# Six places instead of four in two rings of a decoder layer's expert half

## The chip, the core and the metric

One core of a Trainium2 chip runs the whole program. The metric is device time in microseconds (us), the median of several executions. TensorE is PE in the rows, VectorE DVE, ScalarE ACT, GpSimd POOL; SP is the engine that only issues DMAs and waits.

## The reference

Sixteen blocks of 128 tokens, 256 wide, go through one decoder layer: a latent self-attention, a grouped cross-attention to a context, and a mixture of 32 experts. Each has a layer norm ahead and a residual. The second half of the kernel is the mixture:

```python
probs = softmax(x @ gate_weight.T)
top_vals, top_idx = top_k(probs, 8)
# keep the leading experts until 0.8 of their sum, renormalise -> combine [tokens, 32]
for w_gu, w_d, ce in (gate_up_proj, down_proj, combine.T):
    g, u = split(x @ w_gu.T, 2)          # 96 + 96
    out += silu(g) * u @ w_d.T * ce[:, None]
return x + out
```

At most seven experts of a token count, since the eighth can only come after 0.8 of the sum.

## The kernel before, in words

**First half.** Sixteen token blocks pass through attention and gating in an order written out by hand (`ORDER`). Each token's normalised row, with its expert weights, list of targets and token number (297 floats, pitch 304), is scattered seven times into `rows` in HBM, once per chosen expert, so that each expert owns whole blocks of 128 rows. Weights and constants are loaded by SP at the start, under semaphores of their own.

**Second half.** 144 blocks of rows, in 72 pairs. For pair q:

- SP (lines 309 to 329) reads the two block numbers from a table and issues two loads of 148.5 KB into `xblk[q % FEED]` (L323). From q = 4 on it first waits until pair q-4 has been transposed (`XT`), its weights read (`w`) and its targets read (`dst`). Between loads, from q = 4 to 24, it issues a store of padding rows (`pads`, L237), the first after a wait for their table (`lists`, 3). Block loads from q = 26 on also wait for all padding stores and all row scatters. From q = 55 on some loads are followed by a store of a finished token block to the output (`store`, L299), which waits for its sums.
- TensorE (loop at line 346), in iteration q: transposes of pair q+2 (`T_`, L1262), first gate product of q+1 (L1311), transposes of the gated values of q (L1327), second gate product of q+1, down products of q (L1337).
- ScalarE: copies of the transposes (`xt`), tanh (L581), copy of the gated transposes (`hts`), copy of the outputs to `yb[q % FEED]` (`yc`, L593), which from q = 4 on waits until the scatter of pair q-4 has landed (`stored`). In iterations 44 to 71 (`FETCH`) it also issues fourteen fetches of 896 KB, each the seven expert outputs of a token block (L604).
- VectorE, in iteration q: `meta(q+1)` (weights, targets, `dst`; L934 to L945), which waits for the scatter of pair q-7; `ab(q+1)` (gating; L950, L956); three iterations after a fetch its first sums (L962, L964), four after it the others and the residual (L971 to L975).
- POOL scatters the two output blocks of a pair to `parts` in HBM (L441).

Two rings therefore have `FEED` = 4 places: block loads (`xblk`, four slices of `pool_a`) and expert outputs (`yb`, three slices of `PT` and the spent `wq_sb`). The ring of targets has `NDST` = 8.

Of the kernel before, what the change touches and what calls it, by code (L numbers as in the profile page):

```python
# [5 lines left out]
NB, P, D = 16, 128, 256  # L6
KC = D // P
NE, NI, TOP = 32, 96, 8
# [29 lines left out]
DONE = [(max(NA + NE, SENT * (last + 1) + NE) + 1) // 2 for last in EPOCH]  # L38
FETCH = {**{44 + 2 * b: b for b in range(6)}, **{57 + 2 * b: 6 + b for b in range(5)}, **{67 + 2 * b: 11 + b for b in range(3)}}
LATE = (2, 4)  # L40
FEED = 4
NDST = 8
PAUSE_FROM = 13

# [32 lines left out]
def decoder_kernel(nc, x, xT, ctxT, maskT, wgu, wd, gateT, wtokv, wcompT, woutresT, wc2l, wqkv, gb, bout, bo,  # L77
# [4 lines left out]
    with ExitStack() as ctx:  # L82
# [45 lines left out]
        l_cent, l_sum = spare[0][0:DL, :], one()[0:DL, :]  # L128
        l_comp, l_c2l = o_nat[0][0:DL, 0:DC], o_nat[0][0:DL, DC:2 * DC]
        x2 = sb("x2", [P, NB, D])  # L130
        ctx_sb = two("ctx_sb", [P, KC, P])
        mcol = sb("mcol", [P, NB], i32)
        padcol = sb("padcol", [P, NB])
        LN = ("ln1", "lnc", "ln2", "ln3")
# [44 lines left out]
        tbl_f, mine = sb("tbl_f", [P, NBLK]), sb("mine", [P, NBLK])  # L179
        pad = sb("pad", [P, PITCH])  # L180
        pause = sb("pause", [P, 320])
        xblk = [pool_a[:, n * 2 * PITCH:(n + 1) * 2 * PITCH].rearrange("p (j d) -> p j d", j=2) for n in range(FEED)]
        flat, room = PT[:, :, :, :].rearrange("p s h n -> p (s h n)"), iter(range(0, 4096, 2 * NI))

        def shared(n):
# [4 lines left out]
        wjnk, wsl = con[:, 3 * P:3 * P + 4 * NE].rearrange("p (a e) -> p a e", a=4), two("wsl", [P, 2])  # L190
        th, av, hv = ([u.rearrange("p (j n) -> p j n", j=2) for u in shared(2 * NI)] for _ in range(3))
        xTb = [flat[:, at:at + 2 * D].rearrange("p (j d) -> p j d", j=2) for at in (1536, 2048)]
        yb = [flat[:, at:at + 2 * D].rearrange("p (j d) -> p j d", j=2) for at in (2560, 3072, 3584)] + [wq_sb[:, :, :]]
        hTb = [VC[0:NI, n, 0:2, :] for n in range(2)]
        spent = wgu_sb[:, :, :, :].rearrange("p k e n -> p (k e n)")
        NFIN = 5
# [11 lines left out]
        def ring_bank(use, b):  # L208
            return RING[TURN[use, b] % NRING]

        PER = dict(Q2=2, qT=2, mx=6, rmax=6, s=6, e=6, pv=2, vc=2, vt=2, rdx=2, on=2, cu=4, gu=2, keep=2, mr1=2, e8=2, fsum=4)
        names = ("wsum w_tok w_first w_kv w_small w_more w_con wgu wd mcol setup_v setup_g setup_p folded zw "
                 "cen mv1 xeps c mvc rsc chat chatT chT qkv rc rsn qk v_sb qkT qkT_sb "
# [4 lines left out]
                 "tab snap grp cums pick lists "  # L218
# [29 lines left out]
        @block.sync  # L248
        def _(sp):

            def small(name, *loads):
                for dst, src in loads:
                    sp.dma_start(dst, src).then_inc(S[name], 16)

            def ldx_both(b):
                sp.dma_start(xin[b % 2][:, :], x[b]).then_inc(S["x_in"][b % 2], 16)
                sp.dma_start(xinT[b % 2].rearrange("p (k n) -> p k n", k=KC), xT[b]).then_inc(S["xT_in"][b % 2], 16)

            def ldx(b):
                if b >= 2:  # L260
                    sp.wait_ge(S["x1"], nth("x1", b - 2))
                if b != 1:
                    ldx_both(b)
                if b == 0:
                    small("w_first", (con[:, :], con1))
                    small("w_small", (l_outres, woutresT), (l_c2l, wc2l), (gb_sb[:, :], gb))
                    sp.wait_ge(S["zw"], 2)
                    small("w_small", (wqkv_sb[0:DC, :], wqkv), (wback[DC:DC + 1, :], bout))

            def ldc(b):  # L270
                if b >= 2:
                    sp.wait_ge(S["kv"], nth("kv", b - 2))
                sp.dma_start(ctx_sb[b % 2][:, :, :], ctxT[b]).then_inc(S["ctx_in"][b % 2], 16)
                if b == 0:
                    small("w_kv", (wkv_sb[:, :, :], wkv))
                    ldx_both(1)
                    small("mcol", (mcol[:, :], maskT))
                    small("w_more", (wq_sb[:, :, :], wq), (wo_sb[:, :, :], wo), (gate_sb[:, :, :], gateT))
                    small("w_con", (bo_sb[:, :], bo))
                    small("w_con", (cob[:, :], con2))  # L280

            def w(n):
                def f(_):
                    if n < 8:
                        k, e = n // 4, n % 4 * 8
                        small("wgu", (wgu_sb[:, k, e:e + 8, :], wgu[:, k, e:e + 8, :]))
                    else:
                        e = (n - 8) * 16
                        small("wd", (wd_sb[:, e:e + 16, :], wd[:, e:e + 16, :]))
                return f  # L290

            def n3(b):
                if b == 1:
                    sp.wait_ge(S["pad"], 2)
                    sp.dma_start(rows[NE * REG * P:, :], pad[:, :]).then_inc(S["dummy"], 16)

            def store(b):
                sp.wait_ge(S["fadd"], nth("fadd", b))
                sp.dma_start(out[b], total[b % 4]).then_inc(S["out"][b % 4], 16)  # L299

            schedule("SP", {"ldx": ldx, "ldc": ldc, "n3": n3, **{f"w{n}": w(n) for n in range(10)}})

            sp.wait_ge(S["lists"], 1)
            for p in range(2):
                sp.wait_ge(S["sc"][p], 16 * SENT * SEEN // 2)
            sp.wait_ge(S["x1b"], NB)
            sp.wait_ge(S["x1nT"], NB)
            kept = []
            for q in range(NPAIR):
                if 2 * q == NA:  # L310
                    sp.wait_ge(S["lists"], 4)
                    sp.wait_ge(S["padded"], 16 * NE)
                    sp.wait_ge(S["dummy"], 16)
                    for p in range(2):
                        sp.wait_ge(S["sc"][p], 16 * SENT * NB // 2)
                if q >= FEED:
                    sp.wait_ge(S["XT"], nth("XT", q - FEED))
                    sp.wait_ge(S["w"], nth("w", q - FEED))
                    sp.wait_ge(S["dst"], nth("dst", q - FEED))
                for j in range(2):  # L320
                    at = NBLK + 2 * q + j
                    blk = sp.value_load(tbl_i[0:1, at:at + 1], min_val=0, max_val=NE * REG)  # L322
                    sp.dma_start(xblk[q % FEED][:, j, 0:ROW], rows[bass.ds(blk * P, P), 0:ROW]).then_inc(S["bl"][q % FEED], 16)  # L323
                if q == 4:
                    sp.wait_ge(S["lists"], 3)
                pads(sp, PADS_SP.get(q, ()))
                if q - 11 in FETCH:
                    store(FETCH[q - 11])
                    kept.append(FETCH[q - 11])
            for b in range(NB):  # L330
                if b not in kept:
                    store(b)
            for n in range(4):
                sp.wait_ge(S["out"][n], 16 * NB // 4)

        @block.gpsimd
        def _(pool):
# [64 lines left out]

            def r17(b):
                if b == 0:
                    pool.wait_ge(S["w_con"], 2 * 16)
                pool.wait_ge(S["x1"], nth("x1", b))
                gp.tensor_tensor(x2[:, b, :], x1[b % 2][:, :], bo_sb[:, :], ALU.add).then_inc(S["x1b"], 1)

# [2 lines left out]

            def xT(b):
                if b == 0:
                    pool.wait_ge(S["w_con"], 2 * 16)
                if b >= 2:
                    pool.wait_ge(S["sc"][b % 2], landed(b - 2, SENT))
                if b == 0:
                    gp.tensor_copy(pad[:, ROW - 1:ROW], tok8[:, NB:NB + 1]).then_inc(S["pad"], 1)
                gp.tensor_copy(rowb[b % 2][:, ROW - 1:ROW], tok8[:, b:b + 1]).then_inc(S["tokrow"], 1)
# [25 lines left out]
        def _(act):  # L445
# [11 lines left out]
            def mk(_):  # L457
                act.wait_ge(S["w_first"], 16)
                for p in range(2):
                    copy(Q2[p][CR:KR, :, :, :, :].rearrange("p f a h n -> p (f a h n)"), own8[CR:KR, 0:1].to_broadcast([1, 2 * HG * P])).then_inc(S["one"], 1)  # L460

            def r7(b):
                act.wait_ge(S["rsn"], nth("rsn", b))
# [159 lines left out]
        def _(dve):  # L623
# [28 lines left out]
                v.tensor_copy(causLr[H:P, :], causalT[H:P, H:P]).then_inc(S["setup_v"], 1)  # L652

            def mk(_):
                dve.wait_ge(S["mcol"], 16)
                v.tensor_scalar(padcol[:, :], mcol[:, :], 0.0, -BIG, ALU.is_equal, ALU.mult).then_inc(S["pc"], 1)

            def r1(b):
# [96 lines left out]

            def g1(b):
                if b == 0:
                    dve.wait_ge(S["w_con"], 2 * 16)
                    v.tensor_copy(strict16[:, :], strict).then_inc(S["setup_v"], 1)
                    v.tensor_copy(base16[:, :], base).then_inc(S["setup_v"], 1)  # L760
                dve.wait_ge(S["lg"], nth("lg", b))
# [239 lines left out]
        def _(pe):  # L1001
# [75 lines left out]
                halves(R_PS[b % 2], x1[b % 2]).then_inc(S["x1nT"], 1)  # L1077

            def wq_sums(_):
                pe.wait_ge(S["w_more"], 3 * 16)  # L1080
                pe.wait_ge(S["setup_g"], 26)
                for k in range(KC):
                    last = t.matmul(V_PS[:, 0:D], ones[:, :], wq_sb[:, k, :], start=k == 0, stop=k == KC - 1)
# [20 lines left out]
            def kv(b):  # L1104
                o = ring("kv", b)
                if b == 0:
                    pe.wait_ge(S["w_kv"], 16)
                pe.wait_ge(S["ctx_in"][b % 2], landed(b))
                for k in range(KC):
                    last = t.matmul(o[:, 0:2 * GD], ctx_sb[b % 2][:, k, :], wkv_sb[:, k, :], start=k == 0, stop=k == KC - 1)  # L1110
# [9 lines left out]
            def mx(u):  # L1120
# [5 lines left out]
                def f(b):  # L1126
                    o = ring(f"mx{u}", b)
                    if u == 0:
                        if b == 0:
                            pe.wait_ge(S["one"], 2)  # L1130
                        pe.wait_ge(S["KA"], nth("KA", b))
                        pe.wait_ge(S["Q2"], nth("Q2", b, 2))
                    keys = KA[b % 2][0:KR, HG * hf:HG * hf + HG, :]
# [300 lines left out]
```

## Time and profile before

| | us |
|---|---|
| three executions | 588.25, 590.1, 596.12 |
| median | 590.1 |
| the profiled execution | 588.72 |
| its span, first to last instruction | 586.9 |

Over the span TensorE is busy for 87%, VectorE for 66%, POOL for 58%, ScalarE for 57%; the mean granted clock of TensorE is 0.962 of full. The first half ends near 312 us, where the first block is transposed; the last pair's transposes start at 559.0, and some 20 us of scatter, fetch and sums follow. Rows of waits tell who waited (engine, tile, line) for whom, how long in all, how often, and the longest; the chain is followed back from the last instruction. Transposes of a pair are one row of four in the timeline of PE, so the distance of two such rows is an iteration.

### The profile page before, as it was taken

Reading aid. Unit: us, or ns where it says so; the run is one execution under the profiler, and the core shown is the slowest. Engines: PE = TensorE matmul, PEld = TensorE weight load, DVE = VectorE, ACT = ScalarE, POOL = GpSimd, SP = SyncE. Lnnn points to the kernel's source line nnn. Section 1 sums busy time; section 2 is a strip of 40 time slices with the busy share of each in tenths; the row PEclk is TensorE's granted clock in tenths of the full one; section 3 lists DMA queues with packets and bytes.
Section 4 is the critical chain, followed back from the end, with each engine's and each line's share of the span. In section 5 each row is a group of like instructions: output and inputs, shape, how many; then the busy total and the mean of one; then the engine's idle time right before and its main releaser. Section 6 shows DMA issues by size and latency. Waiting matters only on the chain.

```text
span 586.9 us, 13730 instructions
## 1 busy us (share of the span) xinstructions
PE 510.3 (87%) x3369; PEld 410.5 (70%) x3369; DVE 386.3 (66%) x1890; ACT 335.4 (57%) x837; POOL 337.5 (58%) x492
## 2 busy tenths in 40 slices
PE   4789999999999999999876989989999989898860
PEld 2567777777777777777545777768888877677740
DVE  4356887777788777777756544445555548787885
ACT  3476767677776767777432535555556545455530
POOL 4121366666766666676566776555666655555660
PEclk9999999999999999999975989999999989999985
DMA  6323327622222222211115788666546687988854
GB/s 207 134 83 98 125 102 242 189 91 82 102 81 88 80 92 81 93 68 62 75 75 154 246 255 255 205 207 198 163 127 182 187 287 233 300 258 268 278 182 173
DMA packets 52317, 94.04 MB, mean 160 GB/s; under 512 B 10022, under 2 KB 41422, under 8 KB 52050
## 3 DMA queue, kind: packets, MB, share of 16 engines
q1 hardware_dynamic: 36050, 44.70, 26.2%
q0 software_dynamic: 12288, 32.15, 14.5%
q10 hardware_dynamic: 3904, 16.31, 8.7%
q8 instruction: 32, 0.52, 0.4%
q14 instruction: 43, 0.35, 0.2%
HBM read 53.76 MB, written 43.54 MB: 166 GB/s over the span
## 4 chain that ended last, share of the span: by engine, by line
PE 53%; ACT 12%; DMA 10%; DVE 8%; issue 7%; SPq 5%; POOL 4%; ACTq 0%; POOLq 0%; DVEq 0%
PE bank L1311 10%; DMA pool_a<-rows 5%; PE bank L1337 5%; ACT KA L529 5%; PE bank L1163 5%; PE bank L1015 4%; PE bank L1170 4%; ACT Q L452 3%; PE bank L1135 3%; PE bank L1262 3%; PE bank L1185 3%; DMA parts<-PT,dst_all 2%; POOL rows L431 2%; SPq L322 2%; PE bank L1190 2%
## 5 line engine op out<-in xcount | busy, mean ns | idle before, releaser
L441 POOL DMA_INDIRECT parts<-PT,dst_all x108 | 109.4, 1013 | 68.4 <-ACT PT L452 41.7
L431 POOL DMA_INDIRECT rows<-rowb,idx x112 | 110.9, 990 | 50.3 <-DVE rowb L828 24.1
L1311 PE MATMUL bank<-wgu_sb,PT 128*128 x576 | 129.6, 349 | 7.1 <-issue 4.9
L1311 PEld LDWEIGHTS bank<-wgu_sb,PT 128*128 128x128 f32 x576 | 92.8, 195 | 24.5 <-issue 23.2
L452 ACT ACTIVATE PT<-bank 128x512 f32<-128x512 f32 (+1 forms) x158 | 77.4, 513 | 51.9 <-PE bank L1337 31.2
L950 DVE SCALAR_TENSOR_TENSOR PT<-PT,bank 128x192 f32<-128x192 f32 x72 | 25.5, 354 | 86.3 <-ACT PT L581 85.9
L1337 PE MATMUL bank<-wd_sb,VC 96*128 x288 | 75.8, 385 | 3.5 <-ACT VC L452 3.4
L452 ACT ACTIVATE VC<-bank 96x256 f32<-96x256 f32 (+1 forms) x104 | 46.4, 447 | 40.2 <-PE bank L1327 23.6
L541 ACT ACTIVATE PT<-bank 128x512 f32<-128x512 f32 x96 | 52.2, 599 | 15.4 <-PE bank L1170 15.4
L1337 PEld LDWEIGHTS bank<-wd_sb,VC 96*128 96x128 f32 x288 | 52.1, 192 | 10.6 <-issue 6.1
L1262 PE MATMUL bank<-con,pool_a 128*128 128x128 f32 x288 | 45.5, 281 | 9.0 <-DMA pool_a<-rows 8.9
L441 POOL DMA_INDIRECT parts<-wq_sb,dst_all x36 | 36.3, 1009 | 24.0 <-ACT wq_sb L452 16.3
L1262 PEld LDWEIGHTS bank<-con,pool_a 128*128 128x128 f32 x288 | 35.8, 144 | 20.4 <-DMA pool_a<-rows 14.8
L581 ACT ACTIVATE PT<-bank 128x192 f32<-128x192 f32 x72 | 23.8, 331 | 36.6 <-PE bank L1311 35.1
L726 DVE TENSOR_REDUCE NM<-bank 128x4 f32<-128x512 f32 x64 | 41.1, 685 | 4.6 <-PE bank L1136 4.6
L956 DVE SCALAR_TENSOR_TENSOR PT<-PT,wsl,bank 128x96 f32<-128x96 f32 x144 | 38.8, 312 | 2.6
L1163 PE MATMUL bank<-causTr,nident 128*128 128x512 f32 x64 | 27.3, 427 | 12.5 <-ACT Q L452 12.5
L529 ACT ACTIVATE KA<-bank,con 105x128 fp32r<-105x128 f32 x128 | 34.8, 383 | 5.4 <-PE bank L1117 5.4
L452 ACT ACTIVATE Q<-bank 96x512 fp32r<-96x512 f32 (+1 forms) x48 | 34.9, 727 | 4.8 <-PE bank L1150 3.4
L934 DVE SCALAR_TENSOR_TENSOR con<-cob,tbl_f,pool_a 128x32 f32<-128x32 f32 x144 | 30.2, 247 | 0.0
L392 POOL TENSOR_TENSOR qk<-rope_c,rope_s 128x64 f32<-128x64 f32 x16 | 5.1, 317 | 42.7 <-DVE rope_s L679 42.7
L452 ACT ACTIVATE pool_a<-bank 128x256 f32<-128x256 f32 x48 | 18.4, 384 | 19.2 <-PE bank L1010 18.4
(256 smaller groups left out, 1145.4 us busy)
## 6 DMA issues: line engine op xcount, KB each, us to landing
pool_a<-rows SPq DMA_DIRECT2D x144, 148.5 KB
wgu_sb<-wgu_d SPq DMA_DIRECT2D x8, 768.0 KB
pool_a<-parts ACTq DMA_DIRECT2D x5, 896.0 KB
KA<-parts ACTq DMA_DIRECT2D x5, 896.0 KB, 7.2
Q<-parts ACTq DMA_DIRECT2D x4, 896.0 KB
rows<-pad SPq DMA_DIRECT2D x23, 152.0 KB, 1.8
wd_sb<-wd_d SPq DMA_DIRECT2D x2, 1536.0 KB, 9.9
pool_a<-x_d SPq DMA_DIRECT2D x16, 128.0 KB, 2.1
```

The lines of the kernel that those rows point to most:

```text
L431: gp.indirect_dma_start(out=rows, out_offset=bass.IndirectOffsetOnAxis(ap=idx[b % 2][:, k:k + 1], axis=0), in_=rowb[b % 2][:, :], in_offse ...
L441: gp.indirect_dma_start(out=parts, out_offset=bass.IndirectOffsetOnAxis(ap=dst[q % NDST][:, j:j + 1], axis=0), in_=yb[q % FEED][:, j, :], ...
L452: return ac.activation(o, i, ACT.Copy)
L529: last = ac.activation(KA[b % 2][0:MR, g, :], o[0:MR, hf * P:(hf + 1) * P], ACT.Copy, scale=own8[0:MR, g:g + 1])
L541: ac.activation(PT[:, i, :, :].rearrange("p h n -> p (h n)"), ring_bank(f"s{i}", b)[:, :], ACT.Exp, scale=float(HD) ** -0.5).then_inc(S["e ...
L726: last = v.tensor_reduce(NM[:, 2 + pair, at:at + HG], scores.rearrange("p (g m) -> p g m", g=HG), AX, ALU.max, negate=True)
L934: last = v.scalar_tensor_tensor(wjnk[:, 2 * (q % 2) + j, :], iota_e, tbl_f[:, i:i + 1], xblk[q % FEED][:, j, D:D + NE], ALU.is_equal, ALU. ...
L956: last = v.scalar_tensor_tensor(hv[q % 2][:, j, :], av[q % 2][:, j, :], wsl[q % 2][:, j:j + 1], halves[:, j, NI:2 * NI], ALU.mult, ALU.mult)
L1163: t.matmul(o[:, :].rearrange("p (a n) -> p a n", n=H), nident[:, :], later.unsqueeze(1).to_broadcast([P, 2 * HG, H]), start=True, stop=False)
L1262: last = t.transpose(XT_PS[q % 2][:, j * D + k * P:j * D + (k + 1) * P], xblk[q % FEED][:, j, k * P:(k + 1) * P], ident)
L1311: last = t.matmul(GU_PS[q % 2][:, j * 2 * NI:(j + 1) * 2 * NI], xTb[q % 2][:, j, k * P:(k + 1) * P], wgu_sb[:, k, one_of(expert[i]), :].sq ...
L1337: last = t.matmul(Y_PS[q % 2][:, j * D:(j + 1) * D], hTb[q % 2][:, j, :], wd_sb[:, one_of(expert[2 * q + j]), :].squeeze(1), start=True, s ...
```

## The change

`FEED` becomes 6. Places 4 and 5 of the load ring lie in the two `qN` tiles of the first half; places 4 and 5 of the output ring are the context tile (its two halves become one tensor, `ctx_all`) and a new tile. SP waits ahead of load 4 for the last use of `qN`. Four semaphores fall away to make room for the four new ones: loads of the first half share semaphores, so that some waits there become waits for all loads of a group. With `FEED` also change, by their formulas, the waits of load q (for pair q-6), of `yc` (for the scatter of pair q-6), and of the first fetch of an epoch (for the last six scatters instead of four).

```diff
-FEED = 4
+FEED = 6
-        ctx_sb = two("ctx_sb", [P, KC, P])
+        ctx_all = sb("ctx_all", [P, 2 * D])
+        ctx_sb = [ctx_all[:, p * D:(p + 1) * D].rearrange("p (k n) -> p k n", k=KC) for p in range(2)]
-        xblk = [pool_a[:, n * 2 * PITCH:(n + 1) * 2 * PITCH].rearrange("p (j d) -> p j d", j=2) for n in range(FEED)]
+        xblk = [u.rearrange("p (j d) -> p j d", j=2) for u in [pool_a[:, n * 2 * PITCH:(n + 1) * 2 * PITCH] for n in range(4)]
+                + [u[:, :, :, :].rearrange("p a t c -> p (a t c)")[:, 0:2 * PITCH].bitcast(f32) for u in qN]]
-        yb = [flat[:, at:at + 2 * D].rearrange("p (j d) -> p j d", j=2) for at in (2560, 3072, 3584)] + [wq_sb[:, :, :]]
+        yb = [flat[:, at:at + 2 * D].rearrange("p (j d) -> p j d", j=2) for at in (2560, 3072, 3584)] + [wq_sb[:, :, :], ctx_all[:, :].rearrange("p (j d) -> p j d", j=2), sb("yb5", [P, 2, D])[:, :, :]]
...
-                    small("mcol", (mcol[:, :], maskT))
+                    small("w_kv", (mcol[:, :], maskT))
-                    small("w_con", (bo_sb[:, :], bo))
-                    small("w_con", (cob[:, :], con2))
+                    small("w_more", (bo_sb[:, :], bo))
+                    small("w_more", (cob[:, :], con2))
...
                 if 2 * q == NA:
                     sp.wait_ge(S["lists"], 4)
-                    sp.wait_ge(S["padded"], 16 * NE)
-                    sp.wait_ge(S["dummy"], 16)
+                    sp.wait_ge(S["padded"], 16 * (NE + 1))
                     for p in range(2):
                         sp.wait_ge(S["sc"][p], 16 * SENT * NB // 2)
+                if q == 4:
+                    sp.wait_ge(S["qT"], nth("qT", NB - 1, 2))
                 if q >= FEED:
                     sp.wait_ge(S["XT"], nth("XT", q - FEED))
...
             def wq_sums(_):
-                pe.wait_ge(S["w_more"], 3 * 16)
+                pe.wait_ge(S["w_more"], 5 * 16)
...
             def kv(b):
                 if b == 0:
-                    pe.wait_ge(S["w_kv"], 16)
+                    pe.wait_ge(S["w_kv"], 2 * 16)
...
                     if u == 0:
-                        if b == 0:
-                            pe.wait_ge(S["one"], 2)
                         pe.wait_ge(S["KA"], nth("KA", b))
                         pe.wait_ge(S["Q2"], nth("Q2", b, 2))
```

## Rows read from the trace of the kernel before

**Rows 1.** Windows: busy per engine, granted clock, DMA share, GB/s.

```profile
325.88:399.64 73.76, 66.89 (x365) 54.42 (x365) 36.25 (x252) 36.14 (x81) 47.00 (x51) 0.98 0.75 231
407.39:465.15 57.76, 57.76 (x344) 50.30 (x342) 32.17 (x229) 34.15 (x76) 37.02 (x39) 1.00 0.58 165
465.15:513.38 48.23, 42.95 (x236) 35.56 (x234) 31.94 (x177) 23.90 (x52) 27.28 (x27) 0.96 0.83 266
513.38:559.01 45.63, 41.65 (x236) 34.28 (x235) 36.77 (x187) 23.79 (x52) 27.98 (x26) 1.00 0.84 272
530.00:540.00 10.00, 8.23 (x49) 6.65 (x48) 7.43 (x33) 5.05 (x11) 4.98 (x6) 1.00 0.94 322
```

**Rows 2.** Timeline, PE: start, us, line, count [idle before].

```profile
478.99 0.66 PE L1262 MATMUL bank<-con,pool_a 128*128 128x128 f32 x4 [1.45 <-DMA pool_a<-rows]
...
513.38 0.60 PE L1262 MATMUL bank<-con,pool_a 128*128 128x128 f32 x4
...
559.01 0.60 PE L1262 MATMUL bank<-con,pool_a 128*128 128x128 f32 x4
```

**Rows 3.** Line 1262, 465.15 to 559.1: PE idle before it, us, times.

```profile
  DMA pool_a<-rows: 14.8, 13
```

**Rows 4.** Waits of SP, 465.15 to 559.01: us, times, longest.

```profile
SPq L319 <- DVE dst_all L945: 22.5, 18, 5.2
```

**Rows 5.** Waits of SP, 320 to 400.

```profile
SPq L319 <- DVE dst_all L945: 2.9, 1, 2.9
```

**Rows 6.** Waits of ACT, 330 to 587.

```profile
ACT PT L452 <- DMA parts<-PT,dst_all: 3.5, 2, 2.9
```

**Rows 7.** Chain that ended last: start, us, piece.

```profile
290.81 1.02 ACT Q L452
...
390.39 3.21 DMA pool_a<-rows
...
499.93 0.17 DVE dst_all L945
...
502.01 7.77 DMA pool_a<-rows
```

**Rows 8.** Timeline, SP, around the loads of blocks.

```profile
308.96 8.14 SPq L323 DMA_DIRECT2D pool_a<-rows  x8
...
321.05 1.45 SPq L323 DMA_DIRECT2D pool_a<-rows  x2
...
325.88 0.36 SPq L323 DMA_DIRECT2D pool_a<-rows  x1
...
396.10 1.49 SPq L323 DMA_DIRECT2D pool_a<-rows  x2
```

**Rows 9.** Timeline, DVE.

```profile
319.92 0.18 DVE L980 CAST tbl_i<-bank 128x32 int32<-128x32 f32 x1
...
484.23 0.69 DVE L962 TENSOR_TENSOR NM<-pool_a 128x512 f32<-128x512 f32 x1
...
488.78 0.25 DVE L934 SCALAR_TENSOR_TENSOR con<-cob,tbl_f,pool_a 128x32 f32<-128x32 f32 x1
...
495.05 0.24 DVE L934 SCALAR_TENSOR_TENSOR con<-cob,tbl_f,pool_a 128x32 f32<-128x32 f32 x1
```

**Rows 10.** Timeline, ACT.

```profile
471.57 0.34 ACTq L604 DMA_DIRECT2D pool_a<-parts  x1
```

**Rows 11.** Page, part 6: DMA issues, count, KB, us to landing.

```profile
KA<-parts ACTq DMA_DIRECT2D x5, 896.0 KB, 7.2
```

**Rows 12.** Timeline, SP, at the start.

```profile
6.67 0.43 SPq L253 DMA_DIRECT2D mcol<-maskT_d  x1
...
9.05 0.43 SPq L253 DMA_DIRECT2D cob<-con_d  x1
```

**Rows 13.** Timeline, PE, at the start.

```profile
11.93 1.06 PE L1110 MATMUL bank<-wkv_sb,ctx_sb 128*128 128x128 f32 x4
...
19.38 1.91 PE L1083 MATMUL bank<-wq_sb,ones 128*128 128x256 f32 x4
```

More of the change, by code:

```diff
@@ L211, in decoder_kernel @@
         PER = dict(Q2=2, qT=2, mx=6, rmax=6, s=6, e=6, pv=2, vc=2, vt=2, rdx=2, on=2, cu=4, gu=2, keep=2, mr1=2, e8=2, fsum=4)
-        names = ("wsum w_tok w_first w_kv w_small w_more w_con wgu wd mcol setup_v setup_g setup_p folded zw "
+        names = ("wsum w_tok w_first w_kv w_small w_more wgu wd setup_v setup_g setup_p folded zw "
                  "cen mv1 xeps c mvc rsc chat chatT chT qkv rc rsn qk v_sb qkT qkT_sb "
                  "ss smax p rden pT pT_sb oT oT_sb o1 x1 mv2 rs2 x1b x1nT x1nT_sb q qh ql qT Q2 "
[1 row of a table removed]
[1 row of a table added]
                  "mx rmax cT Q3c s e pv vc vt rdx on oT2 oT2_sb wo x2 ve mv3 rs3 x2n "
@@ L294, in n3 @@
                     sp.wait_ge(S["pad"], 2)
-                    sp.dma_start(rows[NE * REG * P:, :], pad[:, :]).then_inc(S["dummy"], 16)
+                    sp.dma_start(rows[NE * REG * P:, :], pad[:, :]).then_inc(S["padded"], 16)
             def store(b):
@@ L404, in r17 @@
                 if b == 0:
-                    pool.wait_ge(S["w_con"], 2 * 16)
+                    pool.wait_ge(S["w_more"], 5 * 16)
                 pool.wait_ge(S["x1"], nth("x1", b))
@@ L413, in xT @@
                 if b == 0:
-                    pool.wait_ge(S["w_con"], 2 * 16)
+                    pool.wait_ge(S["w_more"], 5 * 16)
                 if b >= 2:
@@ L459, in mk @@
                 for p in range(2):
-                    copy(Q2[p][CR:KR, :, :, :, :].rearrange("p f a h n -> p (f a h n)"), own8[CR:KR, 0:1].to_broadcast([1, 2 * HG * P])).then_inc(S["one"], 1)
+                    copy(Q2[p][CR:KR, :, :, :, :].rearrange("p f a h n -> p (f a h n)"), own8[CR:KR, 0:1].to_broadcast([1, 2 * HG * P]))
             def r7(b):
@@ L654, in mk @@
             def mk(_):
-                dve.wait_ge(S["mcol"], 16)
+                dve.wait_ge(S["w_kv"], 2 * 16)
                 v.tensor_scalar(padcol[:, :], mcol[:, :], 0.0, -BIG, ALU.is_equal, ALU.mult).then_inc(S["pc"], 1)
@@ L757, in g1 @@
                 if b == 0:
-                    dve.wait_ge(S["w_con"], 2 * 16)
+                    dve.wait_ge(S["w_more"], 5 * 16)
                     v.tensor_copy(strict16[:, :], strict).then_inc(S["setup_v"], 1)
```

2 rows, old and new, of the table names are left out of this document.

## The prediction

> **What bounds the kernel now.** The change touches only the second half, the loop over 72 pairs of expert blocks, so I read that half in stretches, then who makes TensorE wait in each, then what that waits for.
>
> First the table of stretches [rows 1]. From the transposes of pair 26 to those of pair 45 (407.39 to 465.15, 19 iterations) TensorE is busy for all 57.76 us: 57.76 / 19 = 3.04 us an iteration is what TensorE needs. Before that, from 325.88 to 399.64, it is busy for 66.89 of 73.76 us. After it come two stretches of 13 iterations each: 465.15 to 513.38 (48.23 us, 3.71 each) and 513.38 to 559.01 (45.63 us, 3.51 each); the starts of pairs 58 and 71 are in the TensorE timeline [rows 2]. At 3.04 either would take 39.5 us, so the two lose 8.7 + 6.1 = 14.8 us. They hold the fetches of finished token blocks, 896 KB each, and their DMA share is 0.83 and 0.84 against 0.58 in the quiet stretch.
>
> Then who is late. In these 26 iterations TensorE and its weight loads sat idle ahead of the block transposes for 14.8 us, 13 times, each time until a block load had landed [rows 3]; one such stop is at 478.99. (That figure adds two overlapping engines, so it is a sign, not the price.) TensorE's mean granted clock in the first stretch is 0.96: after the stop it runs for a while at the lower level, 1.2 GHz, and that loss is inside the 8.7 us.
>
> Then why the loads are late. SP, which issues them, waits 22.5 us in the same stretch, 18 times, for `dst` of the pair that held the buffer before [rows 4]. The chain shows one turn: `dst` ready at 500.10, the second load issued at 502.01 and landed 7.77 us later, when TensorE had been waiting for it [rows 7]. In a calmer place a load lands in 3.21 us. With four places load q+4 waits for `dst` of q, which VectorE makes in its iteration q-1, while TensorE needs that block in iteration q+2: three iterations, 9.1 us. The turn above needs (502.01 - 500.10) + 7.77 = 9.7 us, so it stops TensorE in the fetch stretches and not in the quiet one.
>
> The loss from 325.88 to 399.64 is another matter. There SP issues two loads and one padding store a pair. From load 5 to load 24 it takes (396.10 - 325.88) / 19 = 3.70 us a pair [rows 8], over TensorE's 3.04, and between 320 and 400 its one long wait is 2.9 us, at the start [rows 5]. SP is simply busy; more places don't make it faster.
>
> **The change, part by part.**
>
> *Ring of loads, fetch stretches.* Load q now waits for pair q-6, which gives five iterations, 15.2 us at 3.04, to the 9.7 us of the worst turn: 5.5 us over. I take the load waits of both stretches away, and ask what is late next. Two things are.
> VectorE: in fetch iterations it adds three or two sums to its work. One iteration of each kind follow one another without idle from 488.78 to 495.05 [rows 9], so it needs 6.27 / 2 = 3.135 us an iteration, just over TensorE's 3.04. Floor: 13 x 3.135 = 40.8 us a stretch (I charge it for all 13, though one or two have no sums).
> DMA: its busy time is 0.83 x 48.23 = 40.0 us and 0.84 x 45.63 = 38.3 us. The fullest 10 us that I found stand at 0.94 [rows 1]. At that share the same work takes 42.6 and 40.8 us.
> The later of the two sets each stretch: 42.6 and 40.8. Gain 48.2 - 42.6 = 5.6 and 45.6 - 40.8 = 4.8, together 10.4 us. Bounds: nothing (the DMA engines give no more than today) and 14.8 us (all goes back to 3.04).
> By the Trainium skill, "DMA: Bandwidth & Descriptors", section Specifications, HBM gives a core about 358 GB/s; by that figure the 12.8 MB of the first stretch (266 GB/s x 48.23 us) would pass in some 36 us, DMA would bind nowhere, VectorE would set both stretches and the sum would come out near 574. No row of this trace shows a whole stretch at that rate (the fullest 10 us moved 322 GB/s), so the 0.94 stands in my sum.
>
> *Ring of loads, start.* Load 4 no longer waits for `dst` of pair 0. Loads 0 to 3 are eight issues in 8.14 us, 1.11 apart, the last at 316.8 [rows 8], so load 4 is out by 319.4. Before, its two issues stood from 321.05 to 322.50. But SP's program then waits for the table of padding rows, which VectorE writes at 319.92 to 320.10 [rows 9]. SP turns to the first padding store at about 320.2, where it did at 322.5: 2.3 us earlier. From there it keeps its own pace to load 24, and TensorE follows the loads. Gain 2.3 us; bounds nothing and the whole 2.9 us of that wait [rows 5]. The new wait on `qT` ahead of load 4 is for the first half's last query transpose; ScalarE copies its result at 290.81 [rows 7], 18 us before load 0 is issued. Behind it on SP stand all later loads, but it has been met: nothing.
>
> *Ring of expert outputs.* ScalarE's output copy now waits for the scatter of pair q-6 instead of q-4. That wait costs ScalarE 3.5 us in all, in two places, 2.9 us at most [rows 6], the large one near pair 4, where SP's pace overtakes it within a few pairs. Gain on the path nothing; that is also the lower bound, the upper is 3.5 us. The fetch of an epoch's first block now waits for six scatters instead of four, of which the last is the same: nothing.
>
> *Stores of results on SP.* They stand behind load q in the same places. The sums they wait for are made in VectorE's iteration q-7, and with six places the load behind each waits for that iteration's successor anyway. So they hold back no load further: nothing; were the cover gone, each of the 8 stores in the loop would delay a load by at most one VectorE iteration, 3.1 us.
>
> *Merged semaphores, first half.* TensorE's first key product now also waits for the mask, issued at 6.67 and needed at 11.93; the query sums also for the last constants, issued at 9.05 and needed at 19.38 [rows 12, 13]. That leaves 5.3 and 10.3 us for loads of which the slowest in these rows took 7.77 in the fullest stretch and 3.21 in a calm one. Nothing; if the mask took 7.77, 2.5 us once. The wait that is dropped ahead of the score products is met through the query semaphore of the same engine: nothing.
>
> **Sum.** The profiled execution took 588.7 us (span 586.9 and 1.8 around it), 0.2% under the median of 590.1. 588.7 - 10.4 - 2.3 = 576.0 us.
>
> **Rivals.**
>
> *DMA does not give more.* The loads come early, but as the engines already work at 0.83 they push the fetches and scatters back, and the stretches shrink by half or less. For: windows at 0.94 hold TensorE stops too. Against: 0.94 is reached while the deep waits of SP leave gaps. Time: 588.7 - 2.3 - 5.2 = 581.2, from 580 to 586.
>
> *Nothing else is late.* TensorE returns to 3.04 or VectorE's 3.135 everywhere. For: VectorE is busy in only 31.94 of 48.23 us [rows 1]. Against: the DMA share would have to be 40.0 / 40.8 = 0.98 on average in the first stretch. Time: 588.7 - 2.3 - 7.4 - 4.8 = 574.2 by VectorE, 588.7 - 2.3 - 14.8 = 571.6 by TensorE.
>
> *The ring does not limit.* SP's issue pace is the limit everywhere, and 588 stays. For: it is so up to pair 24. Against: SP's 22.5 us of waiting afterwards. Time 586.4 (the start alone) to 588.7.
>
> *Slower: the fetches come too late.* VectorE takes a fetch into its sums in order, ahead of the next pair's `dst` and gate product. The fetch issued at 471.57 is summed at 484.23, 12.7 us later [rows 9, 10], of which 3.5 us are TensorE's stops; without them VectorE asks 9.2 us after the issue, and a fetch lands after 7.2 us in the middle [rows 11]. More loads in flight take DMA time from it. Each us beyond 9.2 costs 14 fetches 14 us: at 10.1 us the gain is gone, at 10.9 the kernel takes 600. Against: it needs fetches half as slow again while the DMA work as a whole fits.
> The Trainium skill, "DMA: Bandwidth & Descriptors", section Queues, rings and completion order, says that each DMA engine takes turns between the queues that have work, a packet from each. By that rule a longer queue of loads gets a turn more often but never more than its turn, which speaks for this rival's mechanism and against its size.
>
> **Chances.** Forecast 0.52 (its own range 573 to 580), DMA does not give more 0.23, nothing else late 0.12, ring does not limit 0.08, slower 0.05. From 571 to 585 no more than 2 in 10 is left out. Faster by over 2% means under about 577 (2% is also about what a measurement of this kernel can tell from no change): all of *nothing else is late* and some seven tenths of the forecast's, 0.48. Slower by over 2%: 0.04. The rest 0.48.
>
> **What would show it.** Right: the wait of the block transposes for loads in the two fetch stretches falls from 14.8 to under 4 us; 13 iterations take about 42.6 and 40.8; DMA share there rises to 0.9 and over; VectorE's idle time shrinks; load 5 is issued near 323.6 and loads keep 3.70 us a pair up to 24; the clock stays at 1.00 in the first fetch stretch. Wrong: stops of the same length with a share of 0.83 (the ring was not the limit), or VectorE idle ahead of its fetch sums (the slower case).

## The result, and the profile after

| | before | after |
|---|---|---|
| median of ten executions each, us | 589.44 | 575.76 |
| lowest to highest | 585.21 to 596.12 | 573.05 to 577.85 |
| profiled execution, us (span) | 588.72 (586.9) | 575.39 (573.6) |

The ratio is 0.977, 95% interval 0.973 to 0.980: 2.3% faster, with an interval that just reaches 2%. Lines of the second half stand one to three later than before: the block transposes are L1263, the gate product L1312, the loads L326, the padding stores L238 and L239.

The table of stretches answers to [rows 1]: first transposes to those of pair 45, then 45 to 58, 58 to 71, and the fullest 10 us found.

```profile
312.39:463.88 151.49, 143.86 (x801) 120.80 (x802) 80.24 (x568) 78.54 (x174) 98.21 (x109) 0.96 0.69 207
463.88:504.83 40.95, 39.75 (x235) 34.43 (x234) 31.93 (x177) 23.48 (x52) 26.83 (x26) 1.00 0.91 299
504.83:545.69 40.86, 39.97 (x236) 34.39 (x235) 36.84 (x187) 23.47 (x52) 28.00 (x27) 1.00 0.89 290
472.25:482.25 10.00, 9.85 (x59) 8.50 (x58) 6.56 (x39) 5.72 (x13) 6.41 (x7) 1.00 0.99 347
```

The stretch ahead of pair 45 took 152.70 us before, so it gave 1.2 us; the first fetch stretch gave 48.23 - 40.95 = 7.3, the second 45.63 - 40.86 = 4.8. Together 13.3, which is the whole difference of the spans. TensorE's clock, 0.96 in the first fetch stretch before, is 1.00 in both.

Who waits in the two fetch stretches (463.88 to 545.69): first the waits of TensorE, then of SP, then of VectorE.

```profile
PE bank L1312 <- issue: 1.6, 4, 0.5
```

```profile
SPq L322 <- DVE dst_all L948: 10.3, 18, 2.1
SPq L301 <- DVE wo_sb L978: 9.0, 2, 5.7
```

```profile
DVE PT L953 <- ACT PT L584: 11.0, 12, 1.5
```

TensorE no longer waits for any load there (14.8 us, 13 times in [rows 3]). SP's wait for `dst` fell from 22.5 to 10.3 us [rows 4]; neither it nor the 9.0 us ahead of two output stores made a load late. VectorE's wait for the tanh was 23.2 us in 17 waits before and is 11.0. What is left of TensorE's waiting is 1.6 us of "issue", a time in which it waited for nothing that the profile names.

SP around the first loads, which answers to [rows 8], with its waits from 312 to 400:

```profile
308.94 8.19 SPq L326 DMA_DIRECT2D pool_a<-rows  x8
317.96 1.45 SPq L326 DMA_DIRECT2D qN<-rows  x2
321.42 1.70 SPq L239 DMA_DIRECT2D rows<-pad  x2
324.05 1.50 SPq L326 DMA_DIRECT2D qN<-rows  x2
...
395.25 1.67 SPq L326 DMA_DIRECT2D pool_a<-rows  x2
```

```profile
SPq L238 <- DVE tbl_i L983: 1.3, 1, 1.3
```

Load 4 goes out at 317.96 instead of 321.05, then SP stands 1.3 us for the padding table, and load 5 goes out at 324.05 instead of 325.88. From there to load 24 it is (395.25 - 324.05) / 19 = 3.75 us a pair; it was 3.70.

The fetches, on ScalarE's queue and in VectorE's sums:

```profile
502.00 0.33 ACTq L607 DMA_DIRECT2D Q<-parts  x1
```

```profile
511.63 0.68 DVE L965 TENSOR_TENSOR NM<-Q 128x512 f32<-128x512 f32 x1
```

VectorE sums this fetch 9.6 us after its issue, where the row of before had 12.7 [rows 9, 10], and does not wait for it.

### The profile page after: what moved, and what is told of

It is laid out like the page before. It is cut to its first block, busy times and chain, and to the rows that moved or that the text cites. A ratio compares the mean times of both kernels' runs of the same rounds, so it can differ in the third digit from the quotient of the medians.

```text
span 573.6 us, 13729 instructions
## 1 busy us (share of the span) xinstructions
PE 503.8 (88%) x3369; PEld 408.6 (71%) x3369; DVE 386.9 (67%) x1890; ACT 334.3 (58%) x837; POOL 337.4 (59%) x492
## 3 DMA queue, kind: packets, MB, share of 16 engines
q0 software_dynamic: 12288, 32.15, 14.8%
## 4 chain that ended last, share of the span: by engine, by line
PE 64%; ACT 12%; DVE 6%; issue 6%; SPq 5%; DMA 4%; POOL 2%; ACTq 0%; POOLq 0%; DVEq 0%
PE bank L1312 15%; PE bank L1338 9%; ACT KA L532 5%; PE bank L1263 5%; PE bank L1164 4%; PE bank L1018 4%; PE bank L1171 4%; PE bank L1136 3%; ACT Q L455 3%; PE bank L1186 3%; PE bank L1328 2%; PE bank L1191 2%; SPq L325 2%; PE bank L1013 2%; DMA pool_a<-rows 2%
## 5 line engine op out<-in xcount | busy, mean ns | idle before, releaser
L1312 PE MATMUL bank<-wgu_sb,PT 128*128 x576 | 127.9, 346 | 6.1 <-issue 4.9
L1312 PEld LDWEIGHTS bank<-wgu_sb,PT 128*128 128x128 f32 x576 | 92.2, 193 | 22.8 <-issue 21.8
L444 POOL DMA_INDIRECT parts<-PT,dst_all x72 | 73.6, 1022 | 40.7 <-ACT PT L455 19.6
L455 ACT ACTIVATE PT<-bank 128x512 f32<-128x512 f32 (+1 forms) x140 | 67.4, 501 | 34.6 <-PE bank L1338 20.7
L1263 PE MATMUL bank<-con,pool_a 128*128 128x128 f32 x192 | 30.6, 283 | 3.9 <-DMA pool_a<-rows 3.9
L444 POOL DMA_INDIRECT parts<-ctx_all,dst_all x24 | 24.4, 1017 | 14.2 <-ACT ctx_all L455 9.9
L444 POOL DMA_INDIRECT parts<-wq_sb,dst_all x24 | 24.2, 1008 | 12.8 <-ACT wq_sb L455 6.8
L1263 PEld LDWEIGHTS bank<-con,pool_a 128*128 128x128 f32 x192 | 24.7, 147 | 9.8 <-DMA pool_a<-rows 5.5
L444 POOL DMA_INDIRECT parts<-yb,dst_all x24 | 24.1, 1003 | 12.6 <-ACT yb L455 7.2
L395 POOL TENSOR_TENSOR qk<-rope_c,rope_s 128x64 f32<-128x64 f32 x16 | 5.1, 318 | 42.3 <-DVE rope_s L682 42.3
```

The source lines that it names most:

```text
L444: gp.indirect_dma_start(out=parts, out_offset=bass.IndirectOffsetOnAxis(ap=dst[q % NDST][:, j:j + 1], axis=0), in_=yb[q % FEED][:, j, :], ...
L455: return ac.activation(o, i, ACT.Copy)
L1263: last = t.transpose(XT_PS[q % 2][:, j * D + k * P:j * D + (k + 1) * P], xblk[q % FEED][:, j, k * P:(k + 1) * P], ident)
L1312: last = t.matmul(GU_PS[q % 2][:, j * 2 * NI:(j + 1) * 2 * NI], xTb[q % 2][:, j, k * P:(k + 1) * P], wgu_sb[:, k, one_of(expert[i]), :].sq ...
```

## The experiments

The measure beside the time is the TensorE timeline of each profiled run: from the first transposes to those of pair 45 (the start), from 45 to 58 (stretch 1) and from 58 to 71 (stretch 2). "Six" and "four" are the places of the load ring.

| run | load ring | median us | ratio to before, 95% | start | stretch 1 | stretch 2 |
|---|---|---|---|---|---|---|
| before | four | 589.4 | | 152.7 | 48.2 | 45.6 |
| after | six | 575.8 | 0.973 to 0.980 | 151.5 | 41.0 | 40.9 |
| in6_out4 | six | 575.3 | 0.971 to 0.980 | 151.1 | 40.3 | 41.6 |
| in4_out6 | four | 590.3 | 0.998 to 1.005 | 152.1 | 47.9 | 47.4 |
| in5_out6 | five | 576.9 | 0.971 to 0.982 | 152.1 | 43.0 | 41.7 |
| less_sums | six | 574.8 | 0.954 to 0.991 | 150.7 | 40.6 | 40.8 |
| small_fetch | six | 570.1 | 0.947 to 0.982 | 150.7 | 39.7 | 39.8 |
| small_fetch_four | four | 574.2 | 0.954 to 0.989 | 154.1 | 39.9 | 41.5 |
| early_sums | six | 578.8 | 0.962 to 0.996 | 150.1 | 43.3 | 43.0 |
| first_table_wait | six | 578.2 | 0.978 to 0.983 | 153.6 | 40.5 | 41.4 |
| pads_to_act | six | 573.2 | 0.968 to 0.977 | 148.0 | 41.6 | 40.9 |
| four_pads_to_act | four | 586.4 | 0.993 to 0.999 | 149.4 | 47.0 | 45.3 |
| early_regs | six | 574.7 | 0.971 to 0.978 | 150.8 | 43.0 | 41.3 |
| pads_to_act_regs | six | 572.4 | 0.969 to 0.974 | 148.2 | 41.4 | 42.3 |

The stretches are of one profile each. Kernels that do the same work in them differ by up to 1.3 us in one with six places (after, in6_out4, first_table_wait, pads_to_act) and by up to 2.1 with four (before, in4_out6, four_pads_to_act), so 41 against 42 tells nothing by itself.

### Which ring

**in6_out4, in4_out6, in5_out6.** The two rings with sizes of their own; the output ring's users count by `FOUT`, the load ring's by `FEED`.

```diff
 FEED = 6
+FOUT = 4
...
-                if q >= FEED:
-                    stored(act, q - FEED)
+                if q >= FOUT:
+                    stored(act, q - FOUT)
...
```

In the second `FEED` = 4 and `FOUT` = 6, in the third 5 and 6.

> Six load places, four output places. Theory (the load ring alone brings the gain): within 1.5 us of the changed kernel, about 576 us; 13 iterations of either fetch stretch in 40.8 to 42 us. Rival (the output ring has a part, since ScalarE waited 3.5 us for scatters): 578 to 580 us, with ScalarE waiting for a scatter near pair 4 again and TensorE behind it.

> Four load places, six output places. Theory (the load ring alone): as the kernel before, 588 to 590 us, the two fetch stretches again near 48 and 46 us. Rival (the output ring has a part): 585 to 587 us.

> Five load places, six output places. A block then has four iterations, 12.2 us at 3.04. Theory (one late turn is a chain of about 9.7 us, which four iterations cover): all of the gain, 575 to 577.5 us. Rival (the loads land later when TensorE runs on, so the sixth place is needed): 578 to 582 us, with load waits of several us left in the first fetch stretch.

Six load places with four output places give the whole gain, and the other way round nothing: in4_out6 stands at 1.002 of the kernel before, and both fetch stretches are as long as before. Waits of TensorE in them, first in in4_out6 (464 to 560), then in the kernel before (465.15 to 559.01) by the same view:

```profile
PE bank L1264 <- DMA pool_a<-rows: 6.8, 7, 2.2
PE bank L1313 <- issue: 3.1, 11, 0.6
```

```profile
PE bank L1262 <- DMA pool_a<-rows: 6.0, 6, 1.6
```

The stops for loads are back, with six output places. (This view counts TensorE's own waits; the 14.8 us of [rows 3] have those of its weight loads too.) Five load places cannot be told from six by the time. In the one profile, the slowest of the run's four executions, stretch 1 is 2 us longer, and TensorE waits for loads again:

```profile
PE bank L1264 <- DMA pool_a<-rows: 2.1, 2, 1.6
```

So late loads, which the rival expected, can come back with five places; whether the sixth is worth time is not shown.

### Why loads were late, and what sets the stretches now

**small_fetch, small_fetch_four.** After and before, with each fetch cut to a seventh of its bytes; the sums read weights (`spent`) in its place.

```diff
-act.dma_start(fin[place(b)], parts[...].rearrange("(p k) d -> p (k d)", k=SENT))
+act.dma_start(fin[place(b)][:, 0:D], parts[...].rearrange("(p k) d -> p (k d)", k=SENT)[:, 0:D])
...
-                f = fin[place(b)]
+                f = spent[:, 2 * SENT * D:3 * SENT * D]
...
```

> The changed kernel with each fetch cut to a seventh (256 of 1792 columns; the sums read weights in place of the rest, so part of the result is left out, VectorE's work stays). Theory (VectorE sets the stretches): both stay at 40.5 to 41 us though the DMA share falls to 0.65 or so. Rival (DMA engines): both fall to 39.5 us.

> The kernel before (four places) with each fetch cut to a seventh, the sums reading weights in place of the rest, so part of the result is left out. Theory (with four places the loads are late because the fetches stretch their landing from about 3 to 7 us): the two stretches fall from 48.2 and 45.6 to 40.5 to 42 us, nearly as with six places. Rival (they are late because VectorE, busy with sums, makes dst late): 44 us and over in each.

With four places and small fetches stretch 1 falls from 48.2 to 39.9 us and stretch 2 from 45.6 to 41.5. Ahead of the block transposes TensorE and its weight loads wait for a load once, for 0.3 us, where they did so for 14.8 us [rows 3]. The ring of four was deep enough; the fetch traffic made its turn too long. (What keeps stretch 2 at 41.5 was not followed up.) The two stretches of small_fetch, with six places:

```profile
463.26:502.91 39.65, 39.63 (x236) 34.41 (x235) 31.84 (x177) 23.45 (x52) 26.82 (x26) 1.00 0.73 212
502.91:542.68 39.77, 39.61 (x235) 34.41 (x234) 36.65 (x187) 23.55 (x52) 27.98 (x26) 1.00 0.60 174
```

That is TensorE at 3.05 us an iteration, with VectorE as busy as in the changed kernel (31.84 and 36.65 us). All eight profiles with six places and whole fetches take at least 40.3 and 40.8 us. So what the changed kernel takes more than small_fetch, 1.3 and 1.1 us, comes with the fetch traffic, and VectorE's work alone is not what sets it.

**less_sums.** The same question from the other side: VectorE's two first sums of a fetch over 32 columns of 512, all fetches whole.

```diff
-v.tensor_tensor(two_rows, f[:, 0:2 * D], f[:, 2 * D:4 * D], ALU.add)
+v.tensor_tensor(two_rows[:, 0:32], f[:, 0:32], f[:, 2 * D:2 * D + 32], ALU.add)
...
```

> The changed kernel with the two first sums of a fetched block made over 32 columns instead of 512, so the rest of the sums is left out (VectorE saves about 1.0 us in one of two fetch iterations). Theory (VectorE, at 3.135 us an iteration, sets both fetch stretches): each falls from 40.9 to about 39.6 to 40.1 us, TensorE's own 3.04. Rival (the DMA engines set them): they stay at 40.6 to 41 us.

```profile
463.10:503.72 40.62, 39.72 (x236) 34.45 (x235) 27.95 (x177) 23.47 (x52) 26.09 (x27) 1.00 0.92 298
503.72:544.49 40.77, 39.72 (x236) 34.46 (x235) 30.99 (x187) 23.59 (x52) 26.56 (x27) 1.00 0.91 295
```

VectorE's busy time falls by 4.0 and 5.9 us, the stretches by 0.3 and 0.1. VectorE is not the floor.

**early_sums.** The slower rival, brought about: VectorE sums each fetch one iteration earlier.

```diff
-if q - 3 in FETCH:
-    first_sums(FETCH[q - 3])
+if q - 2 in FETCH and FETCH[q - 2] < 12:
+    first_sums(FETCH[q - 2])
...
-if q - 4 in FETCH:
-    other_sums(FETCH[q - 4])
+if q - 3 in FETCH:
+    other_sums(FETCH[q - 3])
```

> The changed kernel with the sums of a fetched block one VectorE iteration earlier, so a fetch has about 6.2 us to land instead of 9.4. Theory of the slower rival (VectorE's wait for a late fetch holds everything behind it): fetches land 5.6 to 8.5 us after their issue, so VectorE waits 0 to 2 us ahead of a sum, and each stretch of 13 iterations grows by 2 to 6 us, 580 to 587 us in all. Rival (VectorE has enough slack to absorb it): under 1 us a stretch.

Waits of VectorE in its two stretches, then of TensorE (463 to 550):

```profile
DVE PT L953 <- ACT PT L584: 9.7, 11, 1.8
DVE NM L965 <- DMA pool_a<-parts: 3.2, 4, 1.3
DVE NM L965 <- DMA Q<-parts: 1.4, 1, 1.4
```

```profile
PE bank L1312 <- issue: 3.5, 10, 0.5
PE bank L1328 <- DVE PT L959: 1.9, 3, 0.9
```

VectorE now stands for fetches, 4.6 us in five waits, and the stretches are 2.3 and 2.1 us longer. The mechanism is real and its edge near: asking 3 us earlier meets fetches that have not landed. Of the 4.4 us that the stretches pay, TensorE waits 1.9 us for VectorE's gating, which stands behind these sums in VectorE's order; its waits for "issue" have also grown, from 1.6 to 3.5 us, and that VectorE is behind these too is not shown. Of the twelve sums that were moved five wait for their fetch, 0.5 to 1.4 us each; at least three more start within 0.03 us of its landing, with no wait to be seen. The kernel takes 3 us more.

### The start, and SP's pace

**first_table_wait.** The changed kernel, load 4 alone held back as it was with four places.

```diff
                 if q == 4:
+                    sp.wait_ge(S["XT"], nth("XT", 0))
+                    sp.wait_ge(S["w"], nth("w", 0))
+                    sp.wait_ge(S["dst"], nth("dst", 0))
                     sp.wait_ge(S["qT"], nth("qT", NB - 1, 2))
```

> The changed kernel, but load 4 waits, as with four places, for the transposes, the weighted sum and the scatter table entry of pair 0; loads 5 and on go as with six places. Theory: the part of the gain ahead of the fetches comes from loads 4 and 5 going out ahead of pairs 0 and 1, which starts SyncE's chain of loads and padding stores earlier; with load 4 held back the stretch from the first transposes to those of iteration 45 goes back from 150.8 us to 152 to 153, the stretches with fetches stay at 40.9, and the time is 577 to 578.5. Rival: SyncE makes the lost time up, since six places let it run ahead later; then that stretch stays at 150.5 to 151.2 and the time at 575 to 576.

SP's timeline and its wait from 312 to 400 in this run:

```profile
310.70 8.46 SPq L329 DMA_DIRECT2D pool_a<-rows  x8
323.17 1.45 SPq L329 DMA_DIRECT2D qN<-rows  x2
325.39 1.47 SPq L239 DMA_DIRECT2D rows<-pad  x2
327.63 1.63 SPq L329 DMA_DIRECT2D qN<-rows  x2
```

```profile
SPq L320 <- DVE dst_all L951: 3.1, 1, 3.1
```

One wait of 3.1 us at load 4, and nothing behind it makes it good: the start takes 153.6 us. The six other profiles with six load places and the changed kernel's order on SP (after, in6_out4, less_sums, small_fetch, early_sums, early_regs) take 150.1 to 151.5, 150.8 in the mean. The two stretches stay, and the time rises by 578.23 - 575.76 = 2.5 us. An early load 4 is not the whole of it: in in5_out6 loads 4 and 5 go out as early as with six places (at 318.56 and 324.21), and its start takes 152.1 us, as with four. That is one profile, and why was not followed up.

**pads_to_act, four_pads_to_act.** Eleven of SP's padding stores go to ScalarE's queue, with six and with four places.

```diff
-PADS_ACT = {q: (q - 1,) for q in range(1, 11)}
-PADS_SP = {4: (10, 11), **{q: (q + 7,) for q in range(5, 25)}}
+PADS_ACT = {q: (q - 1,) for q in range(1, 22)}
+PADS_SP = {4 + 2 * n: (21 + n,) for n in range(11)}
```

> The changed kernel with 11 of SP's 22 padding stores moved to ScalarE (one a pair to q = 21 there, one every second pair on SP). Theory (up to pair 24 SP's issue time sets the pace): SP needs about 2.9 us a pair instead of 3.75, iterations 5 to 24 fall from 3.7 to about 3.3 us, where ScalarE's own padding store delays TensorE a little: 567 to 570 us. Rival (the pace there comes from the DMA engines or from ScalarE): 574 to 578 us.

> The kernel before, four places in both rings, with 11 of SyncE's padding stores moved to ScalarE's queue. If SyncE's pace of one pair of loads and one store sets the stretch before the fetches with four places too, the stretch from iteration 5 to 25 falls from 73.8 us by 2 to 3.5 and the time to 586 to 588. If with four places the landing and freeing of a place comes last instead, it stays at 73 to 74 and the time at 589 to 590. The stretches with fetches stay near 48 and 46 in either case.

The start falls from 150.8 to 148.0 us with six places and from 152.9 (mean of before, in4_out6 and small_fetch_four) to 149.4 with four. The stretch from pair 5 to 25 was 73.8 us with four places and is 68.6, a larger fall than expected, and the fetch stretches keep their 47 and 45. So up to pair 24 SP's issue pace holds the kernel back with either ring, and the ring does so only later. With six places the move gave 2.5 us where 6 to 9 were expected. Waits in pads_to_act, SP's and TensorE's, up to 400:

```profile
SPq L322 <- DMA rows<-pad: 9.1, 1, 9.1
```

```profile
PE bank L1338 <- ACT VC L455: 2.2, 8, 0.5
```

Load 26, which waits for all padding stores, now waits for the late ones on ScalarE's queue, and the stretch from pair 26 to 45 takes 59.1 us instead of 57.8. ScalarE, with more to issue, keeps TensorE waiting 2.2 us, where it was 0.6 in the changed kernel.

### The last 1.3 us

**early_regs.** TensorE's sequencer reads each block's expert number into a register (L1302) directly ahead of the gate product. Slow reads there would explain the waits for "issue". The durations of this read in stretch 1 of the changed kernel, and in the quiet stretch from 407.39 to 465.15 of the kernel before (shortest/median/longest ns):

```profile
L1302 PEldq TENSOR_LOAD <-tbl_i x26: 297/304/816, 464.6 to 504.1; - x26
```

```profile
L1301 PEldq TENSOR_LOAD <-tbl_i x38: 297/300/311, 408.1 to 464.4; - x38
```

The run reads the second block's number earlier, ahead of the transposes of the gated values:

```diff
...
                     gu(q + 1, 0)
+                    which(q + 1, 1)
                 hT_(q)
...
```

> The changed kernel, with one thing moved: TensorE's sequencer reads the expert number of the pair's second block into its register earlier, behind the transposes of the pair before, where it used to read it directly ahead of the second block's gate product. Theory: the 1.3 us by which a stretch with fetches is still longer than one with small fetches (40.9 against 39.7) is the slower register reads (up to 0.88 us against 0.30) standing on TensorE's way; then the waits of L1312's group for issue go, the two stretches fall to 39.6 to 40.2 and the run ends 1.5 to 3 us below the changed kernel, near 573. Rival: the reads only stand where TensorE has slack, and the loads or the fetched weights themselves set the 1.3 us; then the stretches stay at 40.7 to 41.1 and the time at 575 to 576.

Waits of TensorE in its two stretches:

```profile
PE bank L1333 <- issue: 1.2, 4, 0.4
PE bank L1317 <- issue: 0.7, 3, 0.3
PE bank L1263 <- DMA pool_a<-rows: 0.5, 1, 0.5
```

The wait did not go, 1.9 us in all against 1.6; most of it moved with the read, to L1333, the transposes that now stand behind it, and the rest is ahead of gate products (L1317). One block load is late as well, by 0.5 us. No stretch got shorter (stretch 1 is 2 us longer, in the slowest of the run's four executions), and the time is the changed kernel's. What the run set out to show, that an earlier read recovers the 1.3 us, is refuted.

**pads_to_act_regs.** Both edits.

> The changed kernel with 11 of SyncE's padding stores moved to ScalarE's queue and the earlier register read, both. If the two gains are of separate stretches they add: 2.4 us of the stores by the run with them alone, and 0 to 3 of the reads, so 570 to 573.5. If the earlier read is worth nothing the run stands with that of the stores alone, 573 to 573.5.

572.4 us: the fastest run here that makes the whole result, but not to be told from pads_to_act alone (573.2).

## Why the prediction came out as it did

**What bounds the kernel: borne out.** The steps were loads late in the fetch stretches because of the ring, SP's pace before them. in6_out4 and in4_out6 put the gain on the load ring, small_fetch_four puts the lateness on the fetch traffic, four_pads_to_act puts the stretch up to pair 24 on SP.

**The sum: 576.0 forecast, 575.4 in the profiled execution, in part by luck.** The fetch stretches gave 1.7 us more than forecast and the start 1.1 us less, so that two misses partly cancel; and the floors that made up the larger term were wrong in kind, as follows.

**The fetch stretches: 10.4 us forecast, 12.1 measured, and both floors were wrong.** "At that share the same work takes 42.6 and 40.8 us" missed in stretch 1, which takes 40.95. The step took 0.94 in one stretch of 10 us of the kernel before for what the DMA engines can give, and the busy time for a fixed amount of work. Neither holds. The trace of the kernel before has a fuller 10 us, and 4 us fuller still, which the step missed:

```profile
529.25:539.25 10.00, 8.23 (x48) 6.76 (x47) 7.10 (x33) 4.82 (x11) 5.35 (x5) 1.00 0.99 342
474.00:478.00 4.00, 3.52 (x21) 2.68 (x19) 2.55 (x16) 2.22 (x5) 2.84 (x3) 1.00 1.03 380
```

And the busy time of stretch 1 went from 0.83 x 48.23 = 40.0 to 0.91 x 40.95 = 37.3 us. A share of busy time read in a stretch that stalls bounds nothing.

"Floor: 13 x 3.135 = 40.8 us a stretch" for VectorE gives the measured length in both stretches, and is wrong all the same: less_sums takes 4 to 6 us of VectorE's work away and the stretches stay; small_fetch leaves all of it and runs at 3.05 us an iteration. The two iterations behind the 3.135 are nearly full (5.88 of 6.27 us busy), but they were charged to all 13: VectorE's busy time in the changed kernel, 31.93 and 36.84 us, is 2.5 and 2.8 us an iteration. What is left above the 39.65 and 39.77 us of small_fetch, 2.4 us, comes with the fetch traffic. Of these 1.6 us show as waits of TensorE behind register reads; since early_regs moved the reads and gained nothing, it is not shown that the reads are the cause of the 2.4.

The stretches of the changed kernel moved 299 and 290 GB/s, the fullest 10 us 347. By the Trainium skill's figure, about 358 GB/s a core ("DMA: Bandwidth & Descriptors", section Specifications), DMA would not bind over a whole stretch, and the trace agrees. For 4 us (474 to 478, the second row above) the kernel before moved 380 GB/s, more than that figure, and the measurement decides.

**The start: 2.3 us forecast, 1.2 in the pair of profiles, 2.1 in the means.** The place was right: SP does stand for the padding table next, and load 5 is earlier by 1.83 us. It was forecast for 323.6 and came at 324.05, since the table itself was written at 320.49 instead of 319.92. Means of the profiles named above give 152.9 - 150.8 = 2.1, and first_table_wait, which takes this step alone away, costs 2.5 us of time.

**The output ring, the merged semaphores and the result stores: nothing, as forecast.** in4_out6 measures the first two at 1.002 (0.998 to 1.005). The result stores were not tried by themselves; SP waits 9.0 us ahead of two of them, and no load is late for it. ScalarE's 3.5 us of waits for scatters [rows 6] are gone from the changed kernel's list and returned nothing; in in6_out4 they are there, 3.7 us, and cost nothing.

**The rivals.** *DMA does not give more* fell with the share of 0.91. *Nothing else is late* is, by its mechanism, nearest to what happened: TensorE is within 1.5 us of its own 39.5 in both stretches. Its time was 571.6; with these 1.4 + 1.4 and the 1.1 us by which the start fell short in this profile it is 575.5, against 575.39 measured. *The ring does not limit* holds up to pair 24. *Slower*: the mechanism is there and stands 3 us of asking time away (early_sums), but the prediction charged all 14 fetches alike for every us. Asking an iteration earlier, when by the middle of 7.2 us [rows 11] all twelve should have been late, made VectorE wait for five.

## What to carry to other kernels

A ring's depth is judged by its longest turn under the traffic of the stretch that it has to last through; removing the traffic or deepening the ring cures the same stall, and the second ring that the same constant sets may need nothing. In a stretch where an issuing engine's pace is the limit, a wait on it is hard to make good: 3.1 us at load 4 cost 2.5 us of time. Do not read a floor from a stalled stretch, neither from a busy share nor from the fullest iterations of an engine: take that engine's work away and look.

## What the runs showed of the hardware that was not expected

TensorE's sequencer reads a register from on-chip memory in 0.30 us in the middle, but single reads took up to 0.88 us where the DMA engines' busy share was near 0.9 (297 to 311 ns in the quiet stretch). Each of the four waits for "issue" in the changed kernel's fetch stretches stands directly behind a long read (0.57, 0.71, 0.82 and 0.88 us; a fifth of 0.62 cost no wait); with small fetches and six places there is no such wait. The two that cost most in stretch 1, in the timeline of TensorE:

```profile
493.58 0.91 PE L1312 MATMUL bank<-wgu_sb,PT 128*128 x4 [0.36 <-issue]
...
500.18 0.91 PE L1312 MATMUL bank<-wgu_sb,PT 128*128 x4 [0.47 <-issue]
```

The Trainium skill, "DMA: Bandwidth & Descriptors", section Latency and other measured facts, gives `tensor_load` a floor of about 600 ns; the rows here, TENSOR_LOAD from on-chip memory, go below it by half, and the measurement decides. Why a read is slow beside heavy traffic was not tried; a kernel that keeps the numbers in registers for longer, or reads several at once, would be the test.
